# Feed-forward projection: TensorE turns and adds the two rotary parts of the queries; VectorE adds only the keys' half

## The chip, the cores and the metric

One core of a Trainium2 chip. It has five engines with a queue of instructions each: TensorE (PE, with its weight loads shown apart as PEld), VectorE (DVE), ScalarE (ACT), GpSimd (POOL) and SyncE (SP, which here only issues DMAs). Each runs its queue in order, and engines wait for one another on semaphores. The metric is the device time of one execution of the whole program, in microseconds, lower is better; several runs are given by their median.

## What is computed

The input is 2048 rows of 128 float32 numbers. Four blocks follow one another, each adding to its input: a gated attention block, a feed-forward stack, a second attention block, and the same feed-forward stack once more. The change lies in the feed-forward stack, which has two layers and so runs four times in all. The part of one layer that matters here, cut from the reference:

```python
qkv = h @ wqkv                                  # 128 -> 3 * 512, 8 heads of 64
q, k, v = jnp.split(qkv, 3, axis=-1)
q = l2norm(q) * qs
k = l2norm(k) * ksc
q = q * cos * scale + rotate_half(q) * sin * scale
k = k * cos / scale + rotate_half(k) * sin / scale
o = local_attention(q, k, v)                    # windows of 64 rows, looking one window back
x = x + o @ wo
```

A second half of the layer (a normalisation and a gated projection) follows and isn't touched.

## The kernel before

The rows are cut into 16 tiles of 128. A layer of the feed-forward stack has three stages, and within each every engine runs its own loop over the 16 tiles, some tiles ahead of or behind the others: the projection stage (functions with `qkv_step`), the band stage (local attention, `band_step`) and the MLP stage (`mlp_step`). The order on each engine is written out by hand in these step functions; nothing reorders it. The band stage begins when the projection stage has delivered its first tiles, and the three stages of the four layers lie one after another in time.

In the projection stage a tile t goes through these steps. The names in italics are the ones that the prediction uses.

- TensorE turns the input tile (*input turn*, L1042), and multiplies it with the weights: queries and keys into two banks (L1058, four matmul instructions), values into a third (L1062). Together they are the *projection*.
- ScalarE copies the turned input (`take_y`), squares queries and keys out of the banks (*squares*, L1248) and copies the values (L1250).
- VectorE sums the squares per head (*sum of squares*, L1359), then rotates: a product with the cosines over all 1024 columns (*cosine product*, L1372), two products of 512 columns each with the sines (L1373, L1374, the *sine products*), and the *add* of the two parts (L1377), 1024 columns from `part` into `rot`. The first 512 columns are the queries, the last 512 the keys.
- GpSimd makes the tables for tile t + 2 (*table product*, L986), clips the sums of squares (*clip*, L992), raises them to the power -1/2 (*power*, L994), and scales the upper half of the keys by the result (*key scale*, L1001). ScalarE scales the lower half (L1259, which waits for the power).
- TensorE turns the queries out of `rot` (*query turn*, L1072, four 128x128 transposes into one bank) and the scaled keys out of `kn` (*key turn*, L1077, four more). ScalarE copies both banks away (L1265, L1267).

On TensorE one step holds the input turn of one tile, the projection of the tile before it and the two turns of the tile three before that. On GpSimd one step holds the table product of tile i and the clip, power and key scale of tile i - 2. The buffers `part`, `rot` and `kn` serve the band stage too: the probabilities lie in `part`, the shifted values, which SyncE's DMAs bring, in `rot`.

The semaphores that the change touches: `rot_part` counts the three products of a tile, `rot_done` the adds, `turned` the tiles whose queries and keys TensorE has turned. In `rotate` the cosine product of tile t waits for the add of tile t - 1 (`rot_done`), because there is one `part`; the add waits for its three products and for the turns of tile t - 3.

Of the kernel before, what the change touches and what calls it, by code (L numbers as in the profile page):

```python
# [31 lines left out]
F_HEADS, F_HD, F_INNER, F_DEPTH = 8, 64, 512, 2  # L32
# [875 lines left out]
def f_layers_phase(nc, prefix, g, dram, app, k):  # L908
# [5 lines left out]
    with ExitStack() as ctx:  # L914
        m = Space(nc, ctx, prefix)
        H, W, H2, LOW = F_HEADS, HALO_F, F_HD // 2, F_HEADS // 2
        CUT = LOW * F_HD
        kq, kb, km = k.qkv, k.band, k.mlp
# [5 lines left out]
        ss = m.sb("ss", [P, 2, 2 * H])  # L924
        ssc = m.sb("ssc", [P, 2 * H])
        tabw = m.sb("tabw", [P, 2, 4, F_HD])
        part = m.sb("part", [P, 2, 2 * F_INNER])
        rot = m.sb("rot", [P, 3, 2 * F_INNER])
        kn = m.sb("kn", [P, 2, F_INNER])
        identr = m.sb("identr", [P, P], F32R)  # L930
        maskr = m.sb("maskr", [P, 2, P], F32R)
# [13 lines left out]
        tmp = m.sb("tmp", [P, D])  # L945
        ps = m.ps("ps", [P, 8, BANK])

        probs = part[:].rearrange("p s (h n) -> p s h n", h=H)
        pts = sq[:].rearrange("p (h n) -> p h n", h=H)
        vs = rot[:].rearrange("p a n -> p (a n)").rearrange("p (r n) -> p r n", n=F_INNER)  # L950
        ots = kn[:, 0, :].rearrange("p (c n) -> p c n", c=4)
        half = (slice(0, W), slice(W, P))
        psT, psV, psO, psW = ps[:, T_BANK], ps[:, V_BANK], ps[:, O_BANK], ps[:, W_BANK]
        psR, psP = ps[:, R_BANK:R_BANK + 2], ps[:, PT_BANK:PT_BANK + 2]
# [26 lines left out]
        def _(pool):  # L981
# [14 lines left out]
            def scale_high(run, t):  # L996
                base = run * NT
                pool.wait_ge(kq.rn_done, t + 1 + base)
                pool.wait_ge(kq.rot_done, t + 1 + base)
                wait(pool, kq.turned, t - 1, base)  # L1000
                pool.tensor_tensor(kn[:, t % 2, CUT:].rearrange("p (h d) -> p h d", d=F_HD),  # L1001
                                   rot[:, t % 3, F_INNER + CUT:].rearrange("p (h d) -> p h d", d=F_HD),
                                   bc(g.rn[:, t, H + LOW:], 2, F_HD), ALU.mult).then_inc(kq.k_high, 1)

            def even(run, u):
# [28 lines left out]
        def _(pe):  # L1034
# [29 lines left out]

            def turn_qk(layer, run, t):
                base = run * NT
                pe.wait_ge(kq.rot_done, t + 1 + base)
                wait(pe, kq.q_kept, t, base)
                if layer and t == 0:
                    pe.wait_ge(km.gated, 3 * base)  # L1070
                for j in range(4):
                    pe.transpose(psR[:, 0, j * P:(j + 1) * P], rot[:, t % 3, j * P:(j + 1) * P], g.ident[:])  # L1072
                pe.wait_ge(kq.k_low, t + 1 + base)
                pe.wait_ge(kq.k_high, t + 1 + base)
                wait(pe, kq.k_kept, t, base)
                for j in range(4):
                    last = pe.transpose(psR[:, 1, j * P:(j + 1) * P], kn[:, t % 2, j * P:(j + 1) * P], g.ident[:])  # L1077
                last.then_inc(kq.turned, 1)
# [158 lines left out]
        def _(act):  # L1237
# [14 lines left out]
            def scale_low(run, t):  # L1252
                base = run * NT
                act.wait_ge(kq.rn_done, t + 1 + base)
                act.wait_ge(kq.rot_done, t + 1 + base)
                wait(act, kq.turned, t - 1, base)
                for h in range(LOW):
                    cut = slice(h * F_HD, (h + 1) * F_HD)
                    last = act.activation(kn[:, t % 2, cut], rot[:, t % 3, F_INNER + h * F_HD:F_INNER + (h + 1) * F_HD],  # L1259
                                          ACT.Identity, bias=g.zcol[:, 0:1], scale=g.rn[:, t, H + h:H + h + 1])  # L1260
                last.then_inc(kq.k_low, 1)

# [91 lines left out]
        def _(dve):  # L1354
# [7 lines left out]
            def rotate(run, t):  # L1362
                base = run * NT
                r4 = psX[t % 2].rearrange("p a (h d) -> p a h d", h=H)
                c4 = part[:, 0, :].rearrange("p (a h d) -> p a h d", a=2, h=H)
                s4 = part[:, 1, :].rearrange("p (a h d) -> p a h d", a=2, h=H)
                cos = bc(tabw[:, t % 2, 0:2, :], 2, H)
                sin = bc(tabw[:, t % 2, 2:4, :], 2, H)
                dve.wait_ge(kq.sq_ready, t + 1 + base)
                dve.wait_ge(kq.tab_ready, t + 1 + base)  # L1370
                wait(dve, kq.rot_done, t, base)
                dve.tensor_tensor(c4, r4, cos, ALU.mult).then_inc(kq.rot_part, 1)  # L1372
                dve.tensor_tensor(s4[:, :, :, 0:H2], r4[:, :, :, H2:], sin[:, :, :, 0:H2], ALU.mult).then_inc(kq.rot_part, 1)  # L1373
                dve.tensor_tensor(s4[:, :, :, H2:], r4[:, :, :, 0:H2], sin[:, :, :, H2:], ALU.mult).then_inc(kq.rot_part, 1)  # L1374
                dve.wait_ge(kq.rot_part, 3 * t + 3 + 3 * base)
                wait(dve, kq.turned, t - 2, base)
                dve.tensor_tensor(rot[:, t % 3, :], part[:, 0, :], part[:, 1, :], ALU.add).then_inc(kq.rot_done, 1)  # L1377

            def bias(run, u):
                base = run * NT  # L1380
# [636 lines left out]
```

## Time and profile before

| | us |
|---|---|
| median of 3 runs | 2492.56 (2492.36 to 2495.14) |
| the profiled execution's own time | 2495.97 |
| span of its trace | 2494.2 |
| VectorE busy | 1898.8 (76%) |
| TensorE busy | 2207.2 (88%) |
| ScalarE busy | 1727.3 (69%) |
| GpSimd busy | 1597.8 (64%) |

The span is the time from the first to the last instruction that the trace holds; the 1.8 us beside it in the profiled execution's own time are the start and the end of the program. The shares are means over stages of very different kinds, so they say little on the stage that is changed. The four projection stages run at about 273 to 361, 488 to 576, 2056 to 2145 and 2271 to 2358 us of the span.

### The profile page before, as it was taken

Reading aid. Unit: us, or ns where it says so; the run is one execution under the profiler, and the core shown is the slowest. Engines: PE = TensorE matmul, PEld = TensorE weight load, DVE = VectorE, ACT = ScalarE, POOL = GpSimd, SP = SyncE. Lnnn points to the kernel's source line nnn. Section 1 sums busy time; section 2 is a strip of 40 time slices with the busy share of each in tenths; the row PEclk is TensorE's granted clock in tenths of the full one; section 3 lists DMA queues with packets and bytes.
Section 4 is the critical chain, followed back from the end, with each engine's and each line's share of the span. In section 5 each row is a group of like instructions: output and inputs, shape, how many; then the busy total and the mean of one; then the engine's idle time right before and its main releaser. Section 6 shows DMA issues by size and latency. Waiting matters only on the chain. (4 is left out here: it accounts for less than half of the span.)

```text
span 2494.2 us, 45962 instructions
## 1 busy us (share of the span) xinstructions
PE 2207.2 (88%) x16472; PEld 1167.6 (47%) x16472; DVE 1898.8 (76%) x2676; ACT 1727.3 (69%) x3665; POOL 1597.8 (64%) x990
## 2 busy tenths in 40 slices
PE   3687579988967999999999999999999958898797
PEld 1463248746843333333333333333333314686487
DVE  6777877796766777787877877778788649778776
ACT  2682588698734777777777777777777748877885
POOL 3000572293213998999989999899999978425722
PEclk9888789999977999999999999999999979999999
DMA  2100102002000000000000000000000000110020
GB/s 72 44 4 1 29 22 64 15 2 53 19 24 1 1 1 1 1 1 1 1 1 1 1 1 1 1 1 1 1 1 1 1 19 11 44 42 15 21 50 18
DMA packets 35526, 36.38 MB, mean 15 GB/s; under 512 B 12948, under 2 KB 24360, under 8 KB 35304
## 3 DMA queue, kind: packets, MB, share of 16 engines
q1 hardware_dynamic: 35304, 33.45, 5.5%
q8 instruction: 135, 2.21, 0.4%
q14 instruction: 87, 0.71, 0.1%
HBM read 12.99 MB, written 1.05 MB: 6 GB/s over the span
## 5 line engine op out<-in xcount | busy, mean ns | idle before, releaser
L1659 POOL TENSOR_TENSOR bh_acc<-bh_acc,bh_pt 128x1024 f32<-128x1024 f32 x448 | 1059.2, 2364 | 106.7 <-ACT bh_pt L1894 50.5
L1796 DVE TENSOR_REDUCE bh_mx<-bh_psM 128x2 f32<-128x1024 f32 x512 | 622.2, 1215 | 249.6 <-PE bh_psM L1692 249.6
L1894 ACT ACTIVATE bh_pt<-bh_psS 128x1024 f32<-128x1024 f32 x512 | 496.9, 1022 | 275.7 <-PE bh_psS L1707 274.8
L1719 PE MATMUL bh_psO<-bh_pt,bh_v 128*64 128x512 f32 x2048 | 495.7, 605 | 0.0
L1707 PE MATMUL bh_psS<-bh_qT,bh_kT 64*128 64x512 f32 x2048 | 484.2, 591 | 1.4 <-ACT bh_psS L1882 1.4
L1882 ACT COPY bh_psS<-bh_row 128x1024 f32<-128x1024 f32 x321 | 324.9, 1030 | 0.0
L1692 PE MATMUL bh_psM<-bh_kr,bh_qr 64*128 64x512 f32 x1024 | 268.1, 518 | 20.9 <-DVE bh_mx L1796 16.5
L1707 PEld LDWEIGHTS bh_psS<-bh_qT,bh_kT 64*128 64x128 f32 x2048 | 193.8, 186 | 142.3 <-issue 94.7
L1829 DVE COPY bh_psS<-bh_row 128x1024 f32<-128x1024 f32 x191 | 232.7, 1219 | 30.1 <-ACT bh_pt L1894 30.0
L1692 PEld LDWEIGHTS bh_psM<-bh_kr,bh_qr 64*128 64x128 f32 x1024 | 105.0, 186 | 307.0 <-issue 302.4
L1719 PEld LDWEIGHTS bh_psO<-bh_pt,bh_v 128*64 128x64 f32 x2048 | 124.3, 136 | 221.4 <-issue 203.0
L1808 DVE RECIPROCAL bh_psW<-bh_psW 128x128 f32<-128x128 f32 x128 | 121.5, 953 | 25.9 <-PE bh_psW L1730 25.9
L1276 ACT ACTIVATE f0l_part<-f0l_ps,f0l_nb,f_rn 128x128 f32<-128x128 f32 x256 | 113.4, 465 | 20.7 <-DVE f0l_nb L1388 20.7
L1276 ACT ACTIVATE f1l_part<-f1l_ps,f1l_nb,f_rn 128x128 f32<-128x128 f32 x256 | 113.4, 464 | 18.7 <-DVE f1l_nb L1388 18.7
L1655 POOL TENSOR_TENSOR bh_acc<-bh_pt 128x1024 f32<-128x1024 f32 x32 | 75.7, 2364 | 67.6 <-ACT bh_pt L1894 67.6
L206 POOL TENSOR_SCALAR f0n_var<-f0n_var 128x4 f32<-128x4 f32 x4 | 1.5, 380 | 178.9 <-DVE f0n_var L191 178.9
L1007 POOL TENSOR_TENSOR f0l_part<-f0l_part,f0l_rs 128x512 f32<-128x512 f32 x32 | 33.3, 1041 | 122.6 <-DVE f0l_rs L1397 122.6
L1007 POOL TENSOR_TENSOR f1l_part<-f1l_part,f1l_rs 128x512 f32<-128x512 f32 x32 | 33.3, 1041 | 120.6 <-DVE f1l_rs L1397 120.6
L994 POOL TENSOR_TENSOR f_rn<-f1l_ssc,g_mhalf 128x16 f32<-128x16 f32 x32 | 93.6, 2926 | 2.7
L994 POOL TENSOR_TENSOR f_rn<-f0l_ssc,g_mhalf 128x16 f32<-128x16 f32 x32 | 93.6, 2926 | 2.7
L1058 PE MATMUL f0l_ps<-f_wqkv,f0l_qhT 128*128 128x512 f32 x128 | 64.1, 624 | 17.7 <-DVE f0l_part L1374 15.7
L591 ACT ACTIVATE aw_probs<-aw_biased,aw_nb 128x96 f32<-128x96 f32 x256 | 73.1, 369 | 9.0 <-DVE aw_nb L553 9.0
(309 smaller groups left out, 4073.4 us busy)
## 6 DMA issues: line engine op xcount, KB each, us to landing
f0l_rot<-f_V SPq DMA_DIRECT2D x64, 128.0 KB, 2.4
f1l_rot<-f_V SPq DMA_DIRECT2D x64, 128.0 KB, 2.4
f_wqkv<-in_wqkv SPq DMA_DIRECT2D x4, 768.0 KB, 4.3
g_tab<-in_tables SPq DMA_DIRECT2D x1, 2048.0 KB, 9.3
f_w<-in_w SPq DMA_DIRECT2D x4, 341.0 KB
a_v<-a_v SPq DMA_DIRECT2D x8, 144.0 KB, 2.7
f_fwo<-in_fwo SPq DMA_DIRECT2D x4, 256.0 KB
out_x<-g_x SPq DMA_DIRECT2D x1, 1024.0 KB, 5.1
```

Of the source, the lines that this page charges most:

```text
L994: pool.tensor_tensor(g.rn[:, t, :], ssc[:], bc(g.mhalf[:, 0], 1, 2 * H), ALU.pow).then_inc(kq.rn_done, 1)
L1276: last = act.activation(probs[:, u % 2, h, :], psS[u % 2][:, h % 2, h // 2 * P:(h // 2 + 1) * P], ACT.Exp, bias=nb[:, u % 2, h:h + 1], sca ...
L1655: pool.tensor_tensor(acc[:, j % 2], pt[:, (n - 1) % RING], pt[:, n % RING], ALU.add)\
L1659: pool.tensor_tensor(acc[:, j % 2], acc[:, j % 2], pt[:, n % RING], ALU.add).then_inc(k.summed, 1)
L1692: last = pe.matmul(psM[:, h, :], qr[half[h], j % 3, q * P:(q + 1) * P], kr[half[h], group(j) % 2, c * BANK:(c + 1) * BANK], start=True, st ...
L1707: last = pe.matmul(psS[:, 2 * (n % 2) + h, :], kT[half[h], group(j) % 2, kt * P:(kt + 1) * P], qT[half[h], j % 3, :], start=False, stop=Tr ...
L1719: last = pe.matmul(psO[half[h], :], v[:, kt, gr * B_HD:(gr + 1) * B_HD], pt[:, n % RING, h, :], start=kt == 0, stop=kt == KEYS - 1)
L1796: dve.tensor_reduce(mx[:, j % 2, q, :, c], psM[:], axis=AX.X, op=ALU.max).then_inc(k.topped, 1)
L1808: dve.reciprocal(psW[:, cut], psW[:, cut]).then_inc(k.inverted, 1)
L1829: dve.tensor_copy(psS[:, 2 * (n % 2):2 * (n % 2) + 2, :], row[:, j % 2]).then_inc(k.filled_dve, 1)
L1882: act.copy(psS[:, 2 * (n % 2):2 * (n % 2) + 2, :], row[:, j % 2]).then_inc(k.filled_act, 1)
L1894: act.activation(pt[:, n % RING], psS[:, 2 * (n % 2):2 * (n % 2) + 2, :], ACT.Exp).then_inc(k.exped, 1)
```

## The change

`part` gets three slots, and each slot holds both parts of one tile. `rot` goes; a new buffer `rotk` holds the added keys alone, also with three slots. VectorE's add takes 512 columns, the keys'. The queries' two parts are never added on VectorE: TensorE turns the cosine part into the bank and then the sine part into the same place without clearing it, so that the bank adds them. That makes eight transposes of a tile's queries where there were four. The query turn now waits for the three products (`rot_part`) and no longer for the add. The wait for `turned` of tile t - 3 moves from the add up to the cosine product, and the wait for the add of the tile before goes. In the band stage the probabilities lie in slot 2 of `part` and the shifted values in slots 0 and 1.

```diff
-        part = m.sb("part", [P, 2, 2 * F_INNER])
-        rot = m.sb("rot", [P, 3, 2 * F_INNER])
+        part = m.sb("part", [P, 3, 2, 2 * F_INNER])
+        rotk = m.sb("rotk", [P, 3, F_INNER])
...
-        probs = part[:].rearrange("p s (h n) -> p s h n", h=H)
+        probs = part[:, 2].rearrange("p s (h n) -> p s h n", h=H)
...
-        vs = rot[:].rearrange("p a n -> p (a n)").rearrange("p (r n) -> p r n", n=F_INNER)
+        vs = part[:, 0:2].rearrange("p a s n -> p (a s n)").rearrange("p (r n) -> p r n", n=F_INNER)
...
             def turn_qk(layer, run, t):
                 base = run * NT
-                pe.wait_ge(kq.rot_done, t + 1 + base)
+                pe.wait_ge(kq.rot_part, 3 * t + 3 + 3 * base)
                 wait(pe, kq.q_kept, t, base)
                 if layer and t == 0:
                     pe.wait_ge(km.gated, 3 * base)
                 for j in range(4):
-                    pe.transpose(psR[:, 0, j * P:(j + 1) * P], rot[:, t % 3, j * P:(j + 1) * P], g.ident[:])
+                    for i in range(2):
+                        pe.matmul(psR[:, 0, j * P:(j + 1) * P], part[:, (t + 1) % 3, i, j * P:(j + 1) * P], g.ident[:],
+                                  start=i == 0, stop=i == 1, is_transpose=True)
...
                 dve.wait_ge(kq.sq_ready, t + 1 + base)
                 dve.wait_ge(kq.tab_ready, t + 1 + base)
-                wait(dve, kq.rot_done, t, base)
+                wait(dve, kq.turned, t - 2, base)
                 dve.tensor_tensor(c4, r4, cos, ALU.mult).then_inc(kq.rot_part, 1)
...
                 dve.wait_ge(kq.rot_part, 3 * t + 3 + 3 * base)
-                wait(dve, kq.turned, t - 2, base)
-                dve.tensor_tensor(rot[:, t % 3, :], part[:, 0, :], part[:, 1, :], ALU.add).then_inc(kq.rot_done, 1)
+                dve.tensor_tensor(rotk[:, t % 3, :], part[:, (t + 1) % 3, 0, F_INNER:], part[:, (t + 1) % 3, 1, F_INNER:],
+                                  ALU.add).then_inc(kq.rot_done, 1)
```

The two key scales read `rotk` in place of the second half of `rot`; nothing else in them changes. The lines of the changed kernel are numbered two higher behind the query turn.

How VectorE's queue stands in the middle of a projection stage (`f0l_` marks the first feed-forward stack, `f0l_ps` the banks, `f0l_tabw` the tables, and `fq_` the semaphores of this stage). One tile and the beginning of the next, before:

```order
L1372 TENSOR_TENSOR f0l_part<-f0l_ps,f0l_tabw 128x1024 [waits fq_rot_done,fq_tab_ready,fq_sq_ready]
L1373 TENSOR_TENSOR f0l_part<-f0l_ps,f0l_tabw 128x16x32
L1374 TENSOR_TENSOR f0l_part<-f0l_ps,f0l_tabw 128x16x32
L1377 TENSOR_TENSOR f0l_rot<-f0l_part 128x1024 [waits fq_turned,fq_rot_part]
L1359 TENSOR_REDUCE f0l_ss<-f0l_sq 128x16 [waits fq_ss_clipped,fq_sq_ready]
```

The same place in the changed kernel:

```order
L1374 TENSOR_TENSOR f0l_part<-f0l_ps,f0l_tabw 128x1024 [waits fq_turned,fq_tab_ready,fq_sq_ready]
L1375 TENSOR_TENSOR f0l_part<-f0l_ps,f0l_tabw 128x16x32
L1376 TENSOR_TENSOR f0l_part<-f0l_ps,f0l_tabw 128x16x32
L1378 TENSOR_TENSOR f0l_rotk<-f0l_part 128x512 [waits fq_rot_part]
L1361 TENSOR_REDUCE f0l_ss<-f0l_sq 128x16 [waits fq_ss_clipped,fq_sq_ready]
```

The order is the same; the add has half the columns, and the wait for `turned` stands three instructions earlier.

TensorE's queue in the same place, as a difference of the two kernels (`f_y` is the layer's input, `f0l_qhT` the turned input, `g_ident` the identity matrix):

```order
 L1058 MATMUL f0l_ps<-f_wqkv,f0l_qhT 128x512 x2
 L1062 MATMUL f0l_ps<-f_wqkv,f0l_qhT 128x512
-L1072 MATMUL f0l_ps<-g_ident,f0l_rot 128x128 x4
-L1077 MATMUL f0l_ps<-g_ident,f0l_kn 128x128 x4
+L1073 MATMUL f0l_ps<-g_ident,f0l_part 128x128 x8
+L1079 MATMUL f0l_ps<-g_ident,f0l_kn 128x128 x4
 L1042 MATMUL f0l_ps<-g_ident,f_y 128x128
```

Four transposes more stand between the projection and the key turn; nothing else moves on this queue.

## Rows read from the trace of the kernel before

**Rows 1.** the head of the profile page, span and instructions.

```profile
span 2494.2 us, 45962 instructions
```

**Rows 2.** groups by line: out<-in xcount | busy us, mean ns | idle before.

```profile
L994 POOL TENSOR_TENSOR f_rn<-f0l_ssc,g_mhalf 128x16 f32<-128x16 f32 x32 | 93.6, 2926 | 2.7
L1377 DVE TENSOR_TENSOR f0l_rot<-f0l_part 128x1024 f32<-128x1024 f32 x32 | 39.2, 1225 | 1.1
L1401 DVE TENSOR_TENSOR f0l_part<-f0l_part,f0l_rs 128x512 f32<-128x512 f32 x32 | 22.1, 692 | 1.1
```

**Rows 3.** busy us of PE, PEld, DVE, ACT, POOL in a stretch; granted clock.

```profile
300.00:320.00 20.00, 17.43 (x62) 8.48 (x63) 19.83 (x22) 19.13 (x46) 19.35 (x17) 1.00 0.00 1
```

**Rows 4.** timeline of one tile, GpSimd and VectorE: start, length (us), what.

```profile
310.03 1.23 DVE L1377 TENSOR_TENSOR f0l_rot<-f0l_part 128x1024 f32<-128x1024 f32 x1
311.01 0.72 POOL L1001 TENSOR_TENSOR f0l_kn<-f0l_rot,f_rn 128x256 f32<-128x256 f32 x1
311.17 1.21 DVE L1359 TENSOR_REDUCE f0l_ss<-f0l_sq 128x16 f32<-128x1024 f32 x1
311.69 0.72 POOL L986 TENSOR_TENSOR f0l_tabw<-g_tab,f_sc 128x256 f32<-128x256 f32 x1
312.30 1.22 DVE L1372 TENSOR_TENSOR f0l_part<-f0l_ps,f0l_tabw 128x1024 f32<-128x1024 f32 x1
312.39 0.24 POOL L992 TENSOR_SCALAR f0l_ssc<-f0l_ss 128x16 f32<-128x16 f32 x1
312.72 2.93 POOL L994 TENSOR_TENSOR f_rn<-f0l_ssc,g_mhalf 128x16 f32<-128x16 f32 x1
315.72 0.72 POOL L1001 TENSOR_TENSOR f0l_kn<-f0l_rot,f_rn 128x256 f32<-128x256 f32 x1
```

**Rows 5.** the key scale's line: shortest, median, longest of 32, in ns.

```profile
L1001 POOL TENSOR_TENSOR f0l_kn<-f0l_rot,f_rn x32: 613/722/1409, 287.0 to 570.8; 128x256 f32<-128x256 f32 x32
```

**Rows 6.** timeline at the start of the first projection stage, adds and GpSimd.

```profile
281.73 1.22 DVE L1377 TENSOR_TENSOR f0l_rot<-f0l_part 128x1024 f32<-128x1024 f32 x1
281.78 1.77 POOL L986 TENSOR_TENSOR f0l_tabw<-g_tab,f_sc 128x256 f32<-128x256 f32 x1 [7.58 <-DVE f0l_part L1374]
286.45 1.23 DVE L1377 TENSOR_TENSOR f0l_rot<-f0l_part 128x1024 f32<-128x1024 f32 x1
286.99 1.15 POOL L1001 TENSOR_TENSOR f0l_kn<-f0l_rot,f_rn 128x256 f32<-128x256 f32 x1
```

**Rows 7.** timeline of TensorE at the first query turn; bracket: idle before.

```profile
286.56 1.96 PE L1058 MATMUL f0l_ps<-f_wqkv,f0l_qhT 128*128 128x512 f32 x4 [1.79 <-DVE f0l_part L1374]
288.35 1.02 PE L1062 MATMUL f0l_ps<-f_wqkv,f0l_qhT 128*128 128x512 f32 x2
289.21 0.60 PE L1072 MATMUL f0l_ps<-g_ident,f0l_rot 128*128 128x128 f32 x4
289.65 0.60 PE L1077 MATMUL f0l_ps<-g_ident,f0l_kn 128*128 128x128 f32 x4
290.08 0.27 PE L1042 MATMUL f0l_ps<-g_ident,f_y 128*128 128x128 f32 x1
```

**Rows 8.** timeline at the end of the first projection stage.

```profile
350.74 1.08 PE L1072 MATMUL f0l_ps<-g_ident,f0l_rot 128*128 128x128 f32 x4 [3.60 <-ACT f_QT L1265]
351.62 1.06 PE L1077 MATMUL f0l_ps<-g_ident,f0l_kn 128*128 128x128 f32 x4
352.48 1.23 DVE L1377 TENSOR_TENSOR f0l_rot<-f0l_part 128x1024 f32<-128x1024 f32 x1
352.77 1.41 POOL L1001 TENSOR_TENSOR f0l_kn<-f0l_rot,f_rn 128x256 f32<-128x256 f32 x1
354.48 2.92 POOL L994 TENSOR_TENSOR f_rn<-f0l_ssc,g_mhalf 128x16 f32<-128x16 f32 x1
357.44 1.43 ACT L1259 ACTIVATE f0l_kn<-f0l_rot,g_zcol,f_rn 128x64 f32<-128x64 f32 x4 [2.33 <-POOL f_rn L994]
359.72 0.46 ACT L1276 ACTIVATE f0l_part<-f0l_ps,f0l_nb,f_rn 128x128 f32<-128x128 f32 x1
```

More of the change, by code:

```diff
@@ L1001, in scale_high @@
                 pool.tensor_tensor(kn[:, t % 2, CUT:].rearrange("p (h d) -> p h d", d=F_HD),
-                                   rot[:, t % 3, F_INNER + CUT:].rearrange("p (h d) -> p h d", d=F_HD),
+                                   rotk[:, t % 3, CUT:].rearrange("p (h d) -> p h d", d=F_HD),
                                    bc(g.rn[:, t, H + LOW:], 2, F_HD), ALU.mult).then_inc(kq.k_high, 1)
@@ L1258, in scale_low @@
                     cut = slice(h * F_HD, (h + 1) * F_HD)
-                    last = act.activation(kn[:, t % 2, cut], rot[:, t % 3, F_INNER + h * F_HD:F_INNER + (h + 1) * F_HD],
+                    last = act.activation(kn[:, t % 2, cut], rotk[:, t % 3, cut],
                                           ACT.Identity, bias=g.zcol[:, 0:1], scale=g.rn[:, t, H + h:H + h + 1])
@@ L1364, in rotate @@
                 r4 = psX[t % 2].rearrange("p a (h d) -> p a h d", h=H)
-                c4 = part[:, 0, :].rearrange("p (a h d) -> p a h d", a=2, h=H)
-                s4 = part[:, 1, :].rearrange("p (a h d) -> p a h d", a=2, h=H)
+                c4 = part[:, (t + 1) % 3, 0, :].rearrange("p (a h d) -> p a h d", a=2, h=H)
+                s4 = part[:, (t + 1) % 3, 1, :].rearrange("p (a h d) -> p a h d", a=2, h=H)
                 cos = bc(tabw[:, t % 2, 0:2, :], 2, H)
```

## Prediction

> **What bounds the kernel now.** The program's span is 2494.2 us [rows 1]; the changed lines run only in the four projection stages. Of those I first looked at a stretch in the middle of one [rows 3]: of 20 us VectorE is busy 19.83, GpSimd 19.35, ScalarE 19.13, TensorE 17.43, at full clock (1.00, 2.4 GHz). Nearly every engine looks full, so busy shares don't say who sets the pace. The timeline does. VectorE's adds start at 281.73 (tile 0) [rows 6] and 352.48 (tile 15) [rows 8]: 15 steps of 4.717 us, with no idle worth naming before the add (1.1 us over 32 of them) [rows 2]. VectorE therefore runs at its own pace of 4.717 us a tile.
>
> GpSimd has the same pace without waiting for anything of VectorE's by semaphore: key scale at 311.01, table product 311.69, clip 312.39, power 312.72, next key scale 315.72 [rows 4], one after the other. Two engines with equal periods and no visible wait are suspicious. The explanation is in the lengths of the key scale: shortest 0.613, median 0.722, longest 1.409 us [rows 5], for the same work. The long ones are those that start while an add runs: 0.29 us after the add's start it takes 1.41 [rows 8], 0.54 after it 1.15 [rows 6], 0.98 after it 0.72 [rows 4]. In all three it ends about 1.69 to 1.70 us after the add's start, as if it could begin only 1.08 to 1.09 us after that start and then took its 0.61. The table product of 281.78 shows the same: 1.77 instead of 0.72, so it began 1.10 after the add [rows 4, 6]. So the add, which reads two operands from SBUF, holds GpSimd's two-operand work back until it is nearly done. That is how GpSimd is locked to VectorE: free of it, a tile costs 4.71 less 0.11, or 4.60 us, and each time it gets ahead it runs into the add and loses the 0.11 again.
>
> The Trainium skill says this as a rule (SBUF — State Buffer, "Who interferes with whom"): a VectorE instruction with two SBUF inputs and a GpSimd instruction that reads SBUF exclude each other, and the first holds on for its whole length. The trace agrees for the key scale and the table product. It doesn't for the power, whose 2.93 us contain the start of nearly every add, and no add is lengthened by it (mean 1.225) [rows 2].
>
> **The change part by part.**
>
> *The add loses 512 columns.* A two-operand SBUF add of 512 columns takes 0.692 on VectorE, the present one 1.225 [rows 2]: 0.53 us a tile less. On VectorE alone that is 4.18 us a tile, and over 64 tiles 34 us. But GpSimd needs 4.60 and is not touched, so it becomes the pace. ScalarE's low key scale waits for the power, and its squares come behind that in its queue; its own work fits, since 19.13 of 20 us [rows 3] is at most 4.51 a tile. VectorE will run ahead for a few tiles and then wait for the squares. The saving is what GpSimd gets out of the shorter add:
>
> - At the start, the table product of tile 2 is held until 0.57 after the add instead of 1.10: 0.53.
> - The key scale of tile 0 was held 0.54 by the add of tile 1 (1.15 against 0.61). That add now starts 0.53 earlier and is 0.53 shorter; the key scale also comes 0.53 earlier, just as the hold ends: another 0.53.
> - For tiles 1 to 13 the hold of 0.11 goes. An add held from 310.03 to 311.12; half as long it would let go at 310.6, before the key scale of 311.01 [rows 4]. 13 times 0.11 is 1.4.
> - Tile 14, which has no table product before it, came early and was held 0.80 (1.41 against 0.61) [rows 8]: 0.8.
>
> Sum to the end of tile 15's power: 3.3 us a layer. That end is the end that counts: the power of 354.48 ends at 357.40, the low key scale starts at 357.44, and on the same queue the band stage's first exponential follows at 359.72 [rows 8]. If GpSimd got only the middle part, it would be 1.4 a layer.
>
> *Four transposes more on TensorE.* Their price as accumulating pairs is in no row. The nearest are the present turns: four from 289.21 to 289.65, 0.11 each, undisturbed; and 0.22 each (350.74 to 351.62) after TensorE had idled 3.60 us [rows 7, 8]. I take 0.11, as the middle of the stage is at full clock. A TensorE tile without waits runs from the projection at 286.56 through the turns to the input turn's end, 290.35 at most: 3.79 us [rows 7]. With 0.44 more it is 4.23, under 4.60, so in the middle the extra work lies in TensorE's waits. It isn't hidden at the end: behind tile 15's turns stand the scores of the second block. I charge one set of four there, 0.44 a layer, between 0 (hidden behind the first block's work on ScalarE and GpSimd) and 0.88.
>
> The Trainium skill speaks against cheap transposes (TensorE: Matmul & The Clock Gate, "Part 4: PE-mode transpose"): about 275 ns for a 128x128 one inside a kernel. Rows 7 show about the same as the length of one and 110 ns as the distance to the next. If the page's figure were the distance, an estimate from it, 3.35 + 8 x 0.275, gives 5.55 us a tile; it would make TensorE the bound, the second rival.
>
> *The moved waits.* The query turn now waits for the products, three tiles back and long done: nothing. The cosine product now waits for the turns of tile t - 3. Behind it stand the sine products and the add, for which the key scales wait, and the next projection, which needs the products. The add came 2.45 us later (310.03 plus 4.717, less 312.30 [rows 4]), and never stood. The turns end at about 290.25 for tile 0 [rows 7], and the cosine product of tile 3 comes about 1.5 us after that even if it is three shortened adds early (312.30 is tile 7's [rows 4]; four times 4.717 before that, less 1.6, is 291.8). With 0.44 more transposing it still has 1 us. If this cover were gone, VectorE would stand for the difference, and would matter only beyond its own 0.42 us of slack a tile. Price: nothing. The wait for the tile before's add falls away; it was on VectorE's own queue and free. Other slots for the probabilities and values cost nothing that a row shows.
>
> *Sum.* 4 x (3.3 - 0.44) = 11.4 us. Against the profiled execution's own 2495.97 (span 2494.2 and 1.8 around it) that is 2484.6. The three runs' median, 2492.56, is 3.4 lower than this execution, so I forecast 2481.2 for the median.
>
> **The rivals.**
>
> *Smaller: the edges don't pay.* Only the 0.11 a tile comes, or TensorE's turns run at 0.22 at both ends and take the edges back. 4 x 1.4 = 5.6, less up to 1.8: 4 to 8 us, about 2486.5. For it: TensorE idles 3.60 us in front of tile 13's turns and is then slow [rows 8]. Against: the GpSimd lengths are the plain work of rows 5.
>
> *TensorE becomes the bound (slower).* If a pair that accumulates ran at 0.22 a transpose, a tile would cost 3.35 + 8 x 0.22 = 5.11 us. That is 0.39 over today's pace, on 13 tiles 5.1, and 0.88 behind tile 15, less the edges' 1.9: 4.1 a layer, 16 us in all, 2509. It decides from 0.17 each, where 3.35 + 8 x 0.17 reaches 4.717; near that point the result is no change, within 5 us. If the length of a transpose were its distance (0.60 for four less 3 x 0.11, so 0.27 [rows 7]), a tile would cost 5.51, and the same sum gives 38 us, 2531; this is what the page's figure amounts to. Against: the same kind of instruction, and 0.11 in rows 7. For: no accumulating transpose stands in the trace.
>
> *The power holds the add (slower).* If the power shut the add out as the add does the key scale, an add that starts inside it would wait for its end, and the key scale for the add: 4.60 + 0.57 = 5.17 us a tile, 0.45 more than now, on 60 tiles 27 us, 2520. Against: today's period would then be 4.60 + 1.10 = 5.7, and it is 4.717. The skill's rule on SBUF, taken whole, asks for this.
>
> *All of it comes.* 64 x 0.53 = 34 us, 2458, if GpSimd weren't the next pace. Against: rows 4, where its four instructions fill the period.
>
> **How the numbers follow.** Forecast (gain 8 to 14 us): 0.65. Smaller gain: 0.16, a quarter of it under 5 us. TensorE near the turning point, no change: 0.07. TensorE slower: 0.06, of which 0.01 at 0.27 a transpose. Power: 0.02. All: 0.04. About 0.2%, 5 us, is what a measurement of this kernel tells from no change. Faster: 0.65 + 0.12 + 0.04 = 0.81; no change 0.04 + 0.07 = 0.11; slower 0.08. The range takes the forecast and the smaller gain, 0.81: from 14 us and 2 us of scatter between runs below the median, 2476, to 4 us below it, 2489.
>
> **What would show it.** Right: add 0.69; in the middle GpSimd's four instructions 4.60 us apart, every key scale 0.61 to 0.65, none at 1.15 or 1.41; VectorE idle about 0.4 us a tile before the sum of squares, ended by ScalarE's squares; eight query turns in 0.9 us; the first exponential of each band stage 3.3 us nearer to the stage's first add. Wrong: key scales still near 0.72 with a period of 4.717, query turns in 1.8 us or more, or TensorE without idle time before its projections.

## The result and the profile after

The changed kernel takes 2481.01 us, the median of five runs (2480.35 to 2485.7), against 2494.5 (2492.36 to 2495.76) for five runs of the kernel before beside it: a ratio of 0.9956, with a 95% interval of 0.9942 to 0.997. It is faster, by 7.5 to 14.5 us by the interval. The forecast was 2481.2 and faster. The head of the profile page after, whose execution took 2481.01 us:

```profile
span 2479.2 us, 46422 instructions
```

That is 15.0 us less span than [rows 1], with 460 instructions more. Two lines of the changed kernel, shortest/median/longest of 32 in ns, the key scale and the add (the line numbers from the query turn on are one or two higher than before):

```profile
L1001 POOL TENSOR_TENSOR f0l_kn<-f0l_rotk,f_rn x32: 613/614/619, 285.5 to 562.0; 128x256 f32<-128x256 f32 x32
L1378 DVE TENSOR_TENSOR f0l_rotk<-f0l_part x32: 691/693/693, 280.8 to 556.8; 128x512 f32<-128x512 f32 x32
```

The key scale no longer varies: 613 to 619 ns, where [rows 5] went up to 1409. The add is 0.69 us. The same stretch as [rows 3], columns as there:

```profile
300.00:320.00 20.00, 17.88 (x81) 10.06 (x80) 18.51 (x23) 19.55 (x49) 19.27 (x19) 1.00 0.00 1
```

VectorE has gone from 19.83 to 18.51 busy us of 20, TensorE from 17.43 to 17.88, ScalarE from 19.13 to 19.55; the clock is 1.00 as before. The start of the first projection stage (start and length in us), beside [rows 6]:

```profile
277.24 1.22 DVE L1361 TENSOR_REDUCE f0l_ss<-f0l_sq 128x16 f32<-128x1024 f32 x1 [5.79 <-ACT f0l_sq L1250]
280.82 0.69 DVE L1378 TENSOR_TENSOR f0l_rotk<-f0l_part 128x512 f32<-128x512 f32 x1
280.86 1.23 POOL L986 TENSOR_TENSOR f0l_tabw<-g_tab,f_sc 128x256 f32<-128x256 f32 x1 [7.58 <-DVE f0l_part L1376]
285.00 0.69 DVE L1378 TENSOR_TENSOR f0l_rotk<-f0l_part 128x512 f32<-128x512 f32 x1
285.55 0.62 POOL L1001 TENSOR_TENSOR f0l_kn<-f0l_rotk,f_rn 128x256 f32<-128x256 f32 x1
```

The table product is held until 0.54 us after the add's start (280.86 + 1.23 - 0.73 = 281.36) where it was 1.10, and the key scale of tile 0 isn't held at all. A tile from the middle, beside [rows 4]:

```profile
308.08 1.22 DVE L1361 TENSOR_REDUCE f0l_ss<-f0l_sq 128x16 f32<-128x1024 f32 x1 [0.34 <-ACT f0l_sq L1250]
308.60 0.61 POOL L1001 TENSOR_TENSOR f0l_kn<-f0l_rotk,f_rn 128x256 f32<-128x256 f32 x1
309.18 0.73 POOL L986 TENSOR_TENSOR f0l_tabw<-g_tab,f_sc 128x256 f32<-128x256 f32 x1
309.87 0.26 POOL L992 TENSOR_SCALAR f0l_ssc<-f0l_ss 128x16 f32<-128x16 f32 x1
310.21 2.93 POOL L994 TENSOR_TENSOR f_rn<-f0l_ssc,g_mhalf 128x16 f32<-128x16 f32 x1
311.66 0.69 DVE L1378 TENSOR_TENSOR f0l_rotk<-f0l_part 128x512 f32<-128x512 f32 x1
313.22 0.61 POOL L1001 TENSOR_TENSOR f0l_kn<-f0l_rotk,f_rn 128x256 f32<-128x256 f32 x1
```

GpSimd's key scales stand 4.62 us apart, and over 13 steps 4.61. The add lies wholly inside the power, and ends 0.87 us before the next key scale. VectorE stands idle for 0.34 us before its sum of squares, until ScalarE's squares are there. TensorE in the same tile, beside [rows 7]; the bracket is idle time and what ended it:

```profile
309.16 1.02 PE L1062 MATMUL f0l_ps<-f_wqkv,f0l_qhT 128*128 128x512 f32 x2
310.61 1.06 PE L1073 MATMUL f0l_ps<-g_ident,f0l_part 128*128 128x128 f32 x8 [0.43 <-ACT f_QT L1267]
311.51 0.60 PE L1079 MATMUL f0l_ps<-g_ident,f0l_kn 128*128 128x128 f32 x4
311.95 0.27 PE L1042 MATMUL f0l_ps<-g_ident,f_y 128*128 128x128 f32 x1
312.06 1.88 PE L1058 MATMUL f0l_ps<-f_wqkv,f0l_qhT 128*128 128x512 f32 x4
```

Eight query turns take 0.90 us (310.61 to 311.51), 0.11 apiece. TensorE's idle time lies before the query turns, 0.43 us, until ScalarE has copied the turned queries of the tile before; the next projection follows the input turn at once. The end of the stage, beside [rows 8]:

```profile
347.46 1.06 PE L1073 MATMUL f0l_ps<-g_ident,f0l_part 128*128 128x128 f32 x8 [3.10 <-DVE f0l_part L1375]
348.36 0.98 PE L1079 MATMUL f0l_ps<-g_ident,f0l_kn 128*128 128x128 f32 x4
349.38 0.61 POOL L1001 TENSOR_TENSOR f0l_kn<-f0l_rotk,f_rn 128x256 f32<-128x256 f32 x1
350.30 2.93 POOL L994 TENSOR_TENSOR f_rn<-f0l_ssc,g_mhalf 128x16 f32<-128x16 f32 x1
353.26 1.44 ACT L1261 ACTIVATE f0l_kn<-f0l_rotk,g_zcol,f_rn 128x64 f32<-128x64 f32 x4 [1.53 <-POOL f_rn L994]
355.54 0.46 ACT L1278 ACTIVATE f0l_part<-f0l_ps,f0l_nb,f_rn 128x128 f32<-128x128 f32 x1
```

The key scale of tile 14 is 0.61 us instead of 1.41, and the first exponential comes 74.72 us after the stage's first add (280.82 to 355.54), where before it was 77.99 (281.73 to 359.72). That is 3.27 us nearer, and 3.24, 3.17 and 3.07 in the other three layers.

From here on one length is compared throughout: from the start of a layer's first sum of squares to the end of tile 15's power, the *stretch*. After, it is 277.24 to 350.30 + 2.93, that is 75.99 us, and 76.02, 76.00 and 75.99 in the other three layers. Before it was 79.25, 79.25, 79.26 and 79.26 (278.15 to 354.48 + 2.92 in the first). So 13.0 of the 15.0 us of span come from there. The rest isn't the change's for certain: the four band stages, whose work is the same, are together 2.0 us shorter, the time to the first projection stage 0.9 shorter, the attention between 1.1 longer. In the nine kernels below, whose band stage is the same too, one such stage varies between 65.9 and 67.7 us from its second block on. The stretch repeats within 0.15 us from layer to layer, and so it tells kernels apart that the total can't.

The stretch of the first layer in its parts, by the starts of the powers, for all kernels (us):

| kernel | to power 0 | power 0 to 1 | 1 to 14 | 14 to 15 | power 15 | stretch | ratio to before |
|---|---|---|---|---|---|---|---|
| before | 5.84 | 5.15 | 60.62 | 4.72 | 2.92 | 79.25 | 1 |
| after | 5.30 | 4.62 | 59.22 | 3.92 | 2.93 | 75.99 | 0.9956 |
| long add | 5.83 | 5.15 | 60.61 | 4.71 | 2.92 | 79.22 | 0.9994 |
| extra product | 5.90 | 5.05 | 64.99 | 3.92 | 3.45 | 83.31 | 1.0067 |
| four turns | 5.31 | 4.61 | 59.23 | 3.92 | 2.93 | 76.00 | 0.9957 |
| sixteen turns | 5.31 | 4.61 | 60.58 | 4.37 | 2.92 | 77.79 | 0.9978 |
| same work | 5.30 | 5.14 | 60.53 | 4.36 | 2.93 | 78.26 | 0.9993 |
| clip early | 5.03 | 4.68 | 59.77 | 3.99 | 2.89 | 76.36 | 0.9960 |
| clip, three heads | 5.04 | 4.79 | 61.10 | 4.11 | 2.89 | 77.93 | 0.9974 |
| clip, keys first | 5.39 | 4.53 | 58.20 | 3.55 | 3.34 | 75.01 | 0.9929 |
| clip, three heads, keys first | 5.38 | 4.53 | 58.20 | 3.65 | 3.34 | 75.10 | 0.9920 |

The 3.45 and 3.34 in the column of power 15 are powers that start while an add runs; the run with one product more takes them up.

### The profile page after: what moved, and what is told of

The parts are those of the page before. It is cut to its first block and busy times, and to the rows that moved or that the text cites. A ratio compares the mean times of both kernels' runs of the same rounds, so it can differ in the third digit from the quotient of the medians.

```text
span 2479.2 us, 46422 instructions
## 1 busy us (share of the span) xinstructions
PE 2211.8 (89%) x16728; PEld 1192.6 (48%) x16728; DVE 1869.2 (75%) x2676; ACT 1727.3 (70%) x3665; POOL 1584.6 (64%) x990
## 5 line engine op out<-in xcount | busy, mean ns | idle before, releaser
L1875 ACT COPY bh_row<-bh_psW 128x512 f32<-128x512 f32 x64 | 37.5, 586 | 56.7 <-PE bh_psW L1752 56.7
```

## The experiments

All are edits of the changed kernel. The theory was that of the prediction: the add holds GpSimd's work with two SBUF operands, so its length counts at the edges of a layer, GpSimd becomes the pace in the middle, and TensorE's further turns cost little. Rivals: VectorE's amount of work is all that counted; or TensorE's part mattered.

**The add long again.**

```diff
-rotk = m.sb("rotk", [P, 3, F_INNER])
+rotk = m.sb("rotk", [P, 3, 2 * F_INNER])
...
-dve.tensor_tensor(rotk[:, t % 3, :], part[:, (t + 1) % 3, 0, F_INNER:], part[:, (t + 1) % 3, 1, F_INNER:],
+dve.tensor_tensor(rotk[:, t % 3, :], part[:, (t + 1) % 3, 0, :], part[:, (t + 1) % 3, 1, :],
```

> The changed kernel with VectorE's add made as long again as it was before the change: it adds cosine and sine parts of queries and keys, 1024 columns. The queries' sum is used by nobody; TensorE still turns and adds the queries' two parts with eight transposes. Theory (the add holds GpSimd back for its own length): back to the pace of before, 4.72 us a tile, key scales up to .72 and one of about 1.4 at tile 15, about 79.25 us in each layer from the first sum of squares to the end of tile 15's power, and so about 2494 us. Rival (the 3.26 us a layer come from moved waits or from TensorE, and the add's length is an onlooker): the stretch stays at 76.0 us and the time at about 2481.

Measured: ratio 0.9994 (0.9984 to 1.0003), stretch 79.22 in all four layers. The end of its first projection stage:

```profile
347.86 1.23 DVE L1378 TENSOR_TENSOR f0l_rotk<-f0l_part 128x1024 f32<-128x1024 f32 x1
348.83 0.72 POOL L1001 TENSOR_TENSOR f0l_kn<-f0l_rotk,f_rn 128x256 f32<-128x256 f32 x1
352.57 1.23 DVE L1378 TENSOR_TENSOR f0l_rotk<-f0l_part 128x1024 f32<-128x1024 f32 x1
352.86 1.41 POOL L1001 TENSOR_TENSOR f0l_kn<-f0l_rotk,f_rn 128x256 f32<-128x256 f32 x1
```

The key scale that starts 0.97 us after the add's start takes 0.72, the one 0.29 after it 1.41, as in [rows 4, 8]. With eight turns on TensorE, the moved waits and the other buffers still in place, every part of the stretch is back at the value of before. The gain in the stretch is the add's 0.53 us a tile and nothing else in the change. By itself the run doesn't say whether it is the hold or VectorE's amount of work.

**Four turns and sixteen.** In the first only the cosine part is turned; the queries' sine part is left out, so the kernel no longer computes the layer. In the second each pair is turned twice:

```diff
-for i in range(2):
-    pe.matmul(psR[:, 0, j * P:(j + 1) * P], part[:, (t + 1) % 3, i, j * P:(j + 1) * P], g.ident[:],
-              start=i == 0, stop=i == 1, is_transpose=True)
+pe.transpose(psR[:, 0, j * P:(j + 1) * P], part[:, (t + 1) % 3, 0, j * P:(j + 1) * P], g.ident[:])
```

```diff
-for i in range(2):
+for i in (0, 1, 0, 1):
```

> The changed kernel with four transposes instead of eight for the queries: only their cosine part is turned, the sine part is left out. Theory (TensorE's four further transposes lie beside other work): 76.0 us in a layer's stretch from first sum of squares to last power, first exponential at most .1 us nearer, 2480.5 to 2481.5 us. Rival (the charge of .44 us a layer that the prediction gave them behind tile 15): .44 us off in each of four layers, 2479.2 us.

> The changed kernel with sixteen transposes for the queries: each pair is turned and added twice into the same place. At .11 us apiece that is .9 us of TensorE more a tile, where the trace of the change shows .42 us of idle time. Theory (transposes cost .11 us each and are free up to that slack, TensorE is the pace beyond it): 4.61 - .42 + .9 = 5.07 us a tile, +.46 over some 13 tiles and up to .9 at the end, 6 to 7 us a layer, about 2505 us. Rival 1 (transposes cost less in a long row, .06 or less): not slower than 2483. Rival 2 (the .42 us are no slack, since the copies on ScalarE wait for the turns too): over 5.3 us a tile and over 2520 us.

Measured with four: ratio 0.9957 (0.9944 to 0.997), stretch 76.00, 76.00, 76.02, 76.01. From the end of the last power to the band stage's first instruction on GpSimd it is 4.47, 5.90, 4.47 and 5.89 us, and with eight turns 4.47, 5.89, 4.58 and 6.08: behind tile 15 the four further turns cost 0.3 us over the whole kernel at most. Sixteen turns show 4.48, 5.89, 4.48 and 5.89, so even the 0.3 isn't theirs. To GpSimd's second block, before whose scores the prediction put its charge, it is 8.97, 10.39, 9.08 and 10.57 us with eight turns, 9.66, 10.39, 8.97 and 10.39 with four, and 9.65, 10.39, 9.64 and 10.38 with sixteen: it scatters by up to 0.7 us, and doesn't grow with the turns from four to eight. TensorE in a tile:

```profile
308.31 0.63 PE L1072 MATMUL f0l_ps<-g_ident,f0l_part 128*128 128x128 f32 x4 [0.63 <-ACT f_QT L1265]
308.80 0.63 PE L1077 MATMUL f0l_ps<-g_ident,f0l_kn 128*128 128x128 f32 x4
309.36 0.33 PE L1042 MATMUL f0l_ps<-g_ident,f_y 128*128 128x128 f32 x1
```

Where eight turns leave 0.43 us of idle time, four leave 0.63. The tile is as long as with eight, 4.61 us: what TensorE saves it waits away, or spends on turns that here stand 0.12 to 0.14 apart (308.31 to 309.36 for eight of both kinds), for which the granted clock of 1.00 shows no reason.

Measured with sixteen: ratio 0.9978 (0.9969 to 0.9988), stretch 77.79. A tile from 313.55 to 318.42:

```profile
313.55 1.88 PE L1058 MATMUL f0l_ps<-f_wqkv,f0l_qhT 128*128 128x512 f32 x4
315.27 1.02 PE L1062 MATMUL f0l_ps<-f_wqkv,f0l_qhT 128*128 128x512 f32 x2
316.12 1.91 PE L1073 MATMUL f0l_ps<-g_ident,f0l_part 128*128 128x128 f32 x16
317.87 0.60 PE L1079 MATMUL f0l_ps<-g_ident,f0l_kn 128*128 128x128 f32 x4
318.31 0.27 PE L1042 MATMUL f0l_ps<-g_ident,f_y 128*128 128x128 f32 x1
```

The sixteen take 1.75 us (316.12 to 317.87), still 0.11 apiece, and TensorE has no idle time left (20.00 busy of 20). The theory's direction held; its sizes, 5.07 us a tile and 6 to 7 us a layer, didn't: the tile is 4.87 and a layer costs 1.8 us more. Two things were wrong. The wait before the query turns covers 0.60 us of possible work and not 0.42, because turns that need not wait start 0.85 us after the value projection ahead of them (315.27 to 316.12), before its 1.02 are over. And TensorE has a lead to use up: the powers stand 4.61 apart for eight steps, and only four take 4.87.

**One product more on VectorE.**

```diff
+dup = m.sb("dup", [P, 2 * F_INNER])
...
 dve.tensor_tensor(s4[:, :, :, 0:H2], r4[:, :, :, H2:], sin[:, :, :, 0:H2], ALU.mult).then_inc(kq.rot_part, 1)
+d4 = dup[:].rearrange("p (a h d) -> p a h d", a=2, h=H)
+dve.tensor_tensor(d4[:, :, :, H2:], r4[:, :, :, 0:H2], sin[:, :, :, H2:], ALU.mult)
 dve.tensor_tensor(s4[:, :, :, H2:], r4[:, :, :, 0:H2], sin[:, :, :, H2:], ALU.mult).then_inc(kq.rot_part, 1)
```

> The changed kernel with one sine product more in each tile: VectorE multiplies half of the projection's columns once more into a scratch tile that nobody reads, about .60 us, which reads one operand from PSUM as the other sine products do. VectorE then has 4.18 + .60 = 4.78 us of work a tile, as much as before the change or a little more, but no longer an add. Theory (it is the add's hold on GpSimd, not VectorE's amount of work): key scales stay at .61, GpSimd is free, VectorE itself sets the pace at about 4.78 us, and a layer's stretch from first sum of squares to last power is 15 x 4.78 + 1.2 + .1 + .33 + 2.93 = 76.3 us, some 2482 to 2484 us in all. Rival (VectorE's amount of work is what cost the time): as before the change, 79.3 us a layer or .06 x 15 more, 2495 to 2498 us.

Measured: ratio 1.0067 (1.0049 to 1.0085), stretch 83.31. Both forecasts missed, by 7 and by 3 to 4 us a layer. One tile of it:

```profile
318.45 0.61 POOL L1002 TENSOR_TENSOR f0l_kn<-f0l_rotk,f_rn 128x256 f32<-128x256 f32 x1
318.65 0.96 DVE L1381 TENSOR_TENSOR f0l_rotk<-f0l_part 128x512 f32<-128x512 f32 x1
319.02 1.18 POOL L987 TENSOR_TENSOR f0l_tabw<-g_tab,f_sc 128x256 f32<-128x256 f32 x1
320.50 2.92 POOL L995 TENSOR_TENSOR f_rn<-f0l_ssc,g_mhalf 128x16 f32<-128x16 f32 x1
323.50 0.61 POOL L1002 TENSOR_TENSOR f0l_kn<-f0l_rotk,f_rn 128x256 f32<-128x256 f32 x1
```

The add now comes 0.6 us later and meets the key scale. Key scale, add and table product follow one another: the key scale runs its 0.61 to 319.06, the add ends at 319.61, 0.55 later, the table product at 320.20, 0.59 later. The add is lengthened from 0.69 to 0.96, which the profiles before and after don't show, and the table product from 0.73 to 1.18. GpSimd's period is 4.61 + 0.45 = 5.06, as measured (318.45 to 323.50), and VectorE's is the same, 4.78 + 0.27 = 5.05: each delays the other once a tile. So the hold works in both directions, whoever comes first has it, and what VectorE's work costs depends on where its add falls in GpSimd's round. This is what the Trainium skill says (SBUF — State Buffer, "Who interferes with whom"): an exclusive lock, and the order of issue decides who blocks. The trace agrees for these three, with 0.96 and 1.18. The power takes part on one side only. At the end of the stage it starts 0.03 us behind an add, and is 3.45 us long instead of 2.92:

```profile
359.06 0.69 DVE L1381 TENSOR_TENSOR f0l_rotk<-f0l_part 128x512 f32<-128x512 f32 x1
359.09 3.45 POOL L995 TENSOR_TENSOR f_rn<-f0l_ssc,g_mhalf 128x16 f32<-128x16 f32 x1
```

It too begins only when the add lets go (359.09 + 3.45 - 2.92 = 359.62, 0.56 us after the add's start). In all the runs 20 powers start while an add runs, and each is 3.34 us long or more; no other is longer than 2.94. The clip, which reads one SBUF operand, is held as well: 0.69 instead of 0.25 us at 354.39 of this run, behind key scale and add. In the other direction the power doesn't hold the add: in the profile after, the add of 311.66 runs its plain 0.69 inside the power of 310.21.

**VectorE's work filled up to that of before, with one SBUF operand.**

```diff
+spare = m.sb("spare", [P, 7])
...
                   ALU.add).then_inc(kq.rot_done, 1)
+dve.tensor_reduce(spare[:], part[:, (t + 1) % 3, 0, 0:448].rearrange("p (h d) -> p h d", d=F_HD), axis=AX.X, op=ALU.add)
```

> The changed kernel with VectorE's work filled up to what it was before: after each add a sum over 448 columns of one SBUF tile (the queries' cosine part) into a scratch tile that nobody reads, about .53 us, as much as the add became shorter. It reads one SBUF operand, not two. VectorE has 4.18 + .53 = 4.71 us a tile. Theory (before the change two things cost time, VectorE's full 4.71 us in the steady tiles and the long add's hold on GpSimd at the edges): key scales all .61, the table product of tile 2 1.23, the pace 4.71 to 4.72 us, and a layer's stretch from first sum of squares to last power 76.0 + 13 x .11 = 77.4 us (77.3 to 77.7), 5 to 7 us slower than the changed kernel, some 7 us ahead of before. Rival 1 (VectorE's amount of work is all there is, no hold): 79.25 us as before the change, ratio 1.000 to before. Rival 2 (only the hold counts, in every tile): GpSimd's pace of 4.61 us stays and the stretch stays at 76.0.

Measured: ratio 0.9993 (0.9983 to 1.0002), stretch 78.26, 78.25, 78.25 and 78.24. It lies between the theory's 77.4 and the first rival's 79.25, and rules out the second. At the start and in the middle:

```profile
285.38 0.69 DVE L1379 TENSOR_TENSOR f0l_rotk<-f0l_part 128x512 f32<-128x512 f32 x1
285.40 1.14 POOL L1002 TENSOR_TENSOR f0l_kn<-f0l_rotk,f_rn 128x256 f32<-128x256 f32 x1
...
313.63 0.69 DVE L1379 TENSOR_TENSOR f0l_rotk<-f0l_part 128x512 f32<-128x512 f32 x1
314.08 0.71 POOL L1002 TENSOR_TENSOR f0l_kn<-f0l_rotk,f_rn 128x256 f32<-128x256 f32 x1
```

The powers are 4.71 us apart, VectorE is busy 19.86 of 20, and the key scale has 0.71 again: VectorE is the pace, and GpSimd's key scale runs into the add's second half and loses 0.10 each time. That this would come back with the short add was not foreseen. The table above then splits the gain of 3.26 us. The 0.54 before power 0 stays gained (5.30): that is the long add's hold alone. Of the last step 0.36 stays gained (4.36 against 4.72), and 0.44 goes. The 0.53 between powers 0 and 1 and nearly all of the middle's 1.40 go (5.14, 60.53). So 2.25 us a layer hang on VectorE's amount of work, which sets when the add comes, and 1.0 on the add's own length. The total shows less than that 1.0 a layer (its interval reaches to 4 us).

**The clip moved to VectorE.** GpSimd is the pace after the change, so its 0.33 us clip went to VectorE, in place in a tile of three buffers. In a second kernel ScalarE also gave a head of the low key scale to GpSimd.

```diff
-ss = m.sb("ss", [P, 2, 2 * H])
+ss = m.sb("ss", [P, 3, 2 * H])
...
-pool.wait_ge(kq.ss_done, t + 1 + base)
-wait(pool, kq.rn_done, t, base)
-pool.tensor_scalar(ssc[:], ss[:, t % 2, :], 1e-24, None, ALU.max).then_inc(kq.ss_clipped, 1)
...
-pool.tensor_tensor(g.rn[:, t, :], ssc[:], bc(g.mhalf[:, 0], 1, 2 * H), ALU.pow).then_inc(kq.rn_done, 1)
+pool.tensor_tensor(g.rn[:, t, :], ss[:, t % 3, :], bc(g.mhalf[:, 0], 1, 2 * H), ALU.pow).then_inc(kq.rn_done, 1)
...
-wait(dve, kq.ss_clipped, t - 1, base)
-dve.tensor_reduce(ss[:, t % 2, :], sq[:].rearrange("p (h d) -> p h d", d=F_HD),
+wait(dve, kq.rn_done, t - 2, base)
+dve.tensor_reduce(ss[:, t % 3, :], sq[:].rearrange("p (h d) -> p h d", d=F_HD),
                   axis=AX.X, op=ALU.add).then_inc(kq.ss_done, 1)
+dve.wait_ge(kq.ss_done, t + 1 + base)
+dve.tensor_scalar(ss[:, t % 3, :], ss[:, t % 3, :], 1e-24, None, ALU.max).then_inc(kq.ss_clipped, 1)
```

```diff
-H, W, H2, LOW = F_HEADS, HALO_F, F_HD // 2, F_HEADS // 2
+H, W, H2, LOW = F_HEADS, HALO_F, F_HD // 2, F_HEADS // 2 - 1
```

> The changed kernel with the clip taken from GpSimd to VectorE, right behind the sum of squares and in its place in a tile of three instead of two buffers. If GpSimd's 4.61 us a tile are the pace after the change, they fall by the clip's .33 to 4.28; VectorE has 4.18 + .1 to .2, and ScalarE, whose tile of copies, key scales and squares fills 4.5 to 4.6 us in the trace of the change, becomes the pace. Theory: 0 to .11 us a tile and some .3 us at the end of a layer, .3 to 1.7 us a layer, 1 to 7 us ahead of the changed kernel (ratio .993 to .9955 to before). Rival 1 (GpSimd alone is the pace): .33 x 15 = 5 us a layer, ratio .988. Rival 2 (the sum of squares must be written out before the clip can start and that gap on VectorE costs more than the clip saves): slower than the changed kernel.

> The same, and one head of the key scale taken from ScalarE to GpSimd: ScalarE scales three heads of the low keys instead of four, .36 us less a tile (about 4.2), GpSimd 320 columns instead of 256, about .13 us more (4.41). Theory: GpSimd is the pace again at 4.41 us, .2 us under the changed kernel in 13 tiles and .2 at the end, 2.8 us a layer, 11 us ahead of the changed kernel (ratio about .991 to before). Rival (TensorE, with about 4.0 us of work a tile, or waits between the engines hold the pace at 4.5 to 4.6): as with the clip moved alone.

Measured: ratios 0.9960 (0.9946 to 0.9973) and 0.9974 (0.9965 to 0.9983), stretches 76.36 and 77.93. Less work on GpSimd made a layer 0.3 to 0.4 and 1.9 us longer, although the ratios alone don't tell these kernels from the changed one (0.9942 to 0.997). The reason stands in the first of the two:

```profile
312.02 0.61 POOL L998 TENSOR_TENSOR f0l_kn<-f0l_rotk,f_rn 128x256 f32<-128x256 f32 x1
312.23 0.95 DVE L1377 TENSOR_TENSOR f0l_rotk<-f0l_part 128x512 f32<-128x512 f32 x1
312.59 1.18 POOL L986 TENSOR_TENSOR f0l_tabw<-g_tab,f_sc 128x256 f32<-128x256 f32 x1
```

The key scale now comes 0.21 us before the add, so add and table product are held as with the extra product: 0.95 and 1.18. What the clip gave back, 0.33, the table product loses as 0.45. In the second the longer key scale, 0.72, makes the add 1.06, and a tile takes 4.79 us where the first has 4.68. The expectations had missed that the clip's removal draws the key scale up to the add. The end of the first run's stage also has an add close behind a power's start:

```profile
349.42 2.89 POOL L991 TENSOR_TENSOR f_rn<-f0l_ss,g_mhalf 128x16 f32<-128x16 f32 x1
349.74 0.69 DVE L1377 TENSOR_TENSOR f0l_rotk<-f0l_part 128x512 f32<-128x512 f32 x1
```

The add starts 0.32 us into the power, in the second run 0.21 (350.23 to 350.44), and has its plain 0.69 in both.

**The add early.** The same two kernels with the keys' sine products and the add ahead of the queries' sine products:

```diff
-dve.tensor_tensor(s4[:, :, :, 0:H2], r4[:, :, :, H2:], sin[:, :, :, 0:H2], ALU.mult).then_inc(kq.rot_part, 1)
-dve.tensor_tensor(s4[:, :, :, H2:], r4[:, :, :, 0:H2], sin[:, :, :, H2:], ALU.mult).then_inc(kq.rot_part, 1)
-dve.wait_ge(kq.rot_part, 3 * t + 3 + 3 * base)
+dve.tensor_tensor(s4[:, 1:2, :, 0:H2], r4[:, 1:2, :, H2:], sin[:, 1:2, :, 0:H2], ALU.mult)
+dve.tensor_tensor(s4[:, 1:2, :, H2:], r4[:, 1:2, :, 0:H2], sin[:, 1:2, :, H2:], ALU.mult).then_inc(kq.rot_part, 1)
+dve.wait_ge(kq.rot_part, 3 * t + 2 + 3 * base)
 dve.tensor_tensor(rotk[:, t % 3, :], part[:, (t + 1) % 3, 0, F_INNER:], part[:, (t + 1) % 3, 1, F_INNER:],
                   ALU.add).then_inc(kq.rot_done, 1)
+dve.tensor_tensor(s4[:, 0:1, :, 0:H2], r4[:, 0:1, :, H2:], sin[:, 0:1, :, 0:H2], ALU.mult)
+dve.tensor_tensor(s4[:, 0:1, :, H2:], r4[:, 0:1, :, 0:H2], sin[:, 0:1, :, H2:], ALU.mult).then_inc(kq.rot_part, 1)
```

> The clip moved to VectorE as in the run before, and VectorE's order changed so that the add is done early: cosine product, the keys' two sine products of 256 columns, the add, then the queries' two sine products. The add then starts about 2.0 us after the sum of squares' end instead of 2.6 and is over .6 us before GpSimd's power ends. Theory (when the clip was moved alone, the add met GpSimd's key scale and table product, and only one of the three ran at a time): add back at .69, key scale at .61, table product at .73; GpSimd has 4.28 us a tile, VectorE 4.18 + .24 for the clip + .12 for two more instructions = 4.54 and is the pace, or ScalarE with 4.6; a layer's stretch 76.0 - .33 - 13 x 0 to .07 = 74.8 to 75.7 us, 1 to 5 us ahead of the changed kernel. Rival (the clip's cost on VectorE, not the meeting, made that run slow): stretch 76.3 or more, and the lengths as in that run.

> The same order on VectorE, and ScalarE scaling three heads of the low keys instead of four. Theory: add .69 and key scale .72 (320 columns, its length alone), table product .73; ScalarE 4.2, GpSimd 4.4, VectorE 4.54 us a tile as the pace; stretch 76.0 - .33 - 13 x .07 + .1 = 74.9 us (74.7 to 75.2), about 4 to 5 us ahead of the changed kernel, where the run without the new order had 77.9. Rival (projections start later because the queries' sine products now end last, and TensorE or ScalarE take the pace): 76 us or more with all lengths short.

Measured: ratios 0.9929 (0.9916 to 0.9942) and 0.9920 (0.9906 to 0.9934), stretches 75.01 and 75.10, both inside the expected ranges. A tile of the second:

```profile
311.11 0.69 DVE L1377 TENSOR_TENSOR f0l_rotk<-f0l_part 128x512 f32<-128x512 f32 x1
311.66 0.72 POOL L998 TENSOR_TENSOR f0l_kn<-f0l_rotk,f_rn 128x320 f32<-128x320 f32 x1
312.55 0.73 POOL L986 TENSOR_TENSOR f0l_tabw<-g_tab,f_sc 128x256 f32<-128x256 f32 x1 [0.16 <-DVE f0l_part L1380]
```

With two VectorE instructions more, add, key scale and table product are all back at the lengths they have alone, and the powers stand 4.55 apart. The two runs differ from those above only in VectorE's queue, its order and the sine products cut in two, and are 1.35 and 2.83 us a layer shorter. With the lengths above, that is the meeting of the add with GpSimd taken away. One meeting is left, which the expectations missed: tile 15's power starts 0.12 and 0.34 us behind an add and takes 3.34 us, 0.45 more than alone. Both kernels are ahead of the changed one, by 0.9 to 1.1 us a layer in the stretch. In the totals this is clear for the second (0.9906 to 0.9934, against 0.9942 to 0.997); the interval of the first ends at 0.9942, where that of the changed kernel begins.

## Why the prediction was right, and where it wasn't

**The hold.** Right, and shown by the runs. The add of 0.69 lets go 0.54 us after its start, the one of 1.225 at 1.08 to 1.10: about 0.14 before its recorded end in both. That GpSimd's key scale holds the add just as well was in none of the prediction's terms, and three expectations failed on it (one product more, and the two with the clip moved). The prediction's "two-operand work" was too narrow, since the clip with one SBUF operand is held. The power, which the prediction left out, is held by the add and doesn't hold it.

**The four gains.** The prediction had 0.53 for the table product of tile 2, 0.53 for the key scale of tile 0, 1.4 for the middle, 0.8 for tile 14. The table shows 0.54, 0.53, 1.40 and 0.80. The pace of 4.60 us is 4.61. ScalarE is almost as slow, which the prediction had too low at 4.51, from its busy time: in the run with the clip moved and the keys first its squares start 4.60 us apart, with no idle time above 0.03 us between its instructions. So GpSimd sets the pace of the changed kernel by about 0.01 us only. In the cause of the second, third and part of the fourth the prediction was one-sided: the same-work run shows that the add's time of arrival, set by VectorE's whole tile, makes 2.25 of the 3.26 us, and its length 1.0.

**The step that missed: 0.44 us a layer behind tile 15 for the four further turns.** The turns cost 0.11 each, as taken, but behind tile 15 the runs show at most 0.19 us in a layer, 0.3 in all instead of 1.8, and sixteen turns don't even show that. The prediction's lower bound, 0, was the better figure. With the charge the sum said 11.4 us; the projection stages gained 13.0.

**The level.** 2481.2 against 2481.01 is closer than the reasoning deserves. The sum was 1.6 too low, and the median it was taken from, 2492.56, was 1.9 under the 2494.5 of the five runs beside the changed kernel. The two offset each other: the medians are 13.5 us apart, and not 11.4.

**The signs.** Add, key scales, VectorE's idle time, the eight turns in 0.90 us and the first exponential (3.07 to 3.27 us nearer) were as named. One sign was badly chosen: "TensorE without idle time before its projections" was to show an error, and it happened in the middle of the stage. The idle time had only moved to before the query turns, 0.43 us.

**The rivals.** The smaller gain fell, since the edges paid 1.87 us a layer. TensorE as the bound fell with 0.11 us a turn, in rows of eight and of sixteen. The Trainium skill's 275 ns (TensorE: Matmul & The Clock Gate, "Part 4: PE-mode transpose") agrees with the length of one float32 turn here, 0.27 in the row of the input turn, and not with what one costs in a row, its distance of 0.11. The power that shuts out the add fell with the add's 0.69 inside it. All 34 us fell with GpSimd's 4.61.

What stays open is what a power does in its first 0.2 us. One that starts behind an add is held (3.45 and 3.34 us), and an add that starts 0.21 us or more behind a power's start isn't (0.69); no run here has an add nearer behind one.

## What to carry to other kernels

Where two engines show the same period and neither waits for the other by semaphore, compare the shortest and the longest of each line: a length that varies for the same work marks a held instruction. Such a hold depends on where the two meet, so a saving on either engine can bring them together (clip early: 0.33 us a tile less work on GpSimd, 0.3 to 0.4 us a layer longer), and a reordering that keeps them apart can be worth more than the saving. Compare a stretch between two fixed events, which here repeats within 0.15 us, when the totals scatter by several.

## What the runs showed of the hardware

- VectorE's add and GpSimd's key scale and table product hold each other: add 0.69 to 0.96 behind a key scale, table product 0.73 to 1.18 behind an add.
- The add also holds GpSimd's clip of one SBUF operand (0.25 to 0.69) and its power (2.92 to 3.45), but an add that starts 0.21 us or more into a power keeps its 0.69.
- A turn that adds onto one before it costs the same 0.11 us as a plain one: 0.90 for eight, 1.75 for sixteen. After 3.10 us of idle time, where four plain turns had taken 0.88 (after 3.60) [rows 8], eight took 0.90 (347.46 to 348.36). The slower rows begin behind them: the four key turns are 0.98 long, against 0.60 in the middle. The granted clock agrees: before, it is 0.50 (1.2 GHz) from 350 to 353, over the four plain turns; after, it is 1.00 (2.4 GHz) from 347 to 348, 0.72 from 348 to 349 and 0.50 from 349 to 351. With sixteen turns, and 0.77 us of idle time before the same row (348.35), it is 1.00 from 345 to 352.
- VectorE's instruction to clip 128x16 values is 0.17 us long, GpSimd's 0.25 with 0.33 to the next; behind the sum whose result it needs, it costs VectorE about 0.2 us.
